# Reordering first transfers, pads, weights, statistics and copies in a routed expert kernel

### What is the reference?

```python
def reference(x, adj, W, a, Wr, br, W1, b1, W2, b2):      # x (32, 256, 128), adj (256, 256)
    n = layernorm(x)
    h = n @ W
    e = leaky_relu((h @ a[:128])[:, :, None] + (h @ a[128:])[:, None, :], 0.2)
    att = softmax(where(adj > 0, e, -9e15))
    x = x + elu(att @ h)                                   # one graph of 256 nodes at a time
    t = layernorm(x).reshape(8192, 128)
    top, idx = top_k(t @ Wr + br, 2)                       # 64 experts
    gates = softmax(top)
    y = sum over the two experts of gate * (relu(t @ W1[e] + b1[e]) @ W2[e] + b2[e])
    return x + y
```

### Which lines change?

- The third transfer of x waits until adj has landed. The a vector is loaded after adj, b1 after Wr and br.
- Pads of the early region wait for x; pads of the late region are issued after the copies. Half of the weights (four parts, each now at twice the old number of graphs) is issued before the copies, half after the late pads.
- The copies are issued in a loop of 8 turns with 8 copies each, whose 8 source rows are read at once.
- The statistics of x for graphs 6 to 31 are computed four graphs a turn in turns 2 to 8, with bn_aggr, into a `mom` that has room for all graphs.
- The split of br and the copy of b1 (`route_bias`, with `route_setup` on TensorE) move from before the first turn into turns 1 and 2, and the waits for them into turns 2 and 6. ScalarE copies the first transposed x ahead of the rest.

```diff
...
                 body(u, False, False)
             body(TURNS - 1, False, True)
 
-        def word_of(engine, word, most):
-            return nc.values_load(word, engines=(engine,), min_val=0, max_val=most,
-                                  skip_runtime_bounds_check_because="the plan bounds each word that it writes")
-
         def within(r, least, most):
             return nc.s_assert_within(r, least, most,
                                       skip_runtime_bounds_check_because="the branch taken bounds it")
...
         @block.sync
         def _(sp):
             for q, (first, last) in enumerate(zip(X_TILES, X_TILES[1:])):
+                if q == len(X_TILES) - 2:
+                    sp.wait_ge(adj_in, 16 * GT)
                 sp.dma_start(x_all[:, first:last, :], x_v[:, first:last, :]).then_inc(x_in[q], 16)
 
-            sp.wait_ge(fill_done, FILLS)
-            for pads in (pads_a, pads_b):
-                sp.dma_start(pads, pad[:, None, :].to_broadcast([P, NE, ROW])).then_inc(pads_out, 16)
-
-            for q in range(W_PARTS):
+            def load_weights(q):
                 e = slice(q * NE // W_PARTS, (q + 1) * NE // W_PARTS)
-                sp.wait_ge(o_done, 2 * q + 1)
+                every = NG // W_PARTS
+                sp.wait_ge(o_done, every * q + every // 2)
                 sp.dma_start(w1b[:, e, 0:HID], W1[e].rearrange("e d n -> d e n")).then_inc(w1_in, 16)
-                sp.wait_ge(o_done, 2 * q + 2)
+                sp.wait_ge(o_done, every * q + every)
                 for c in range(HC):
                     sp.dma_start(w2[:, e, c, :], W2[e, c * P:(c + 1) * P, :].rearrange("e n d -> n e d"))\
                       .then_inc(w2_in, 16)
 
+            def load_pads(pads):
+                sp.dma_start(pads, pad[:, None, :].to_broadcast([P, NE, ROW])).then_inc(pads_out, 16)
+
+            sp.wait_ge(fill_done, FILLS)
+            sp.wait_ge(x_in[-1], 16)
+            load_pads(pads_a)
+            for q in range(W_PARTS // 2):
+                load_weights(q)
+
             sp.wait_ge(left_done, 1)
-            sp.wait_ge(pads_out, 32)
+            sp.wait_ge(pads_out, 16)
             for i in range(NR):
                 sp.wait_ge(scattered[i], GT * TOPK * 16 * MID // NR)
-            with sp.Fori(0, NE, 1) as e:
-                r = word_of(mybir.EngineType.SP, left_src[0:1, bass.ds(e, 1)], NE * REG_A - P)
-                sp.dma_start(xs_b[bass.ds(e * REG_B + PAD_B - P, P), :], xs_a[bass.ds(r, P), :])\
-                  .then_inc(copied, 16)
+            with sp.Fori(0, NE // UN, 1) as v:
+                source = words_of(mybir.EngineType.SP, left_src[0:1, bass.ds(v * UN, UN)], NE * REG_A - P)
+                for k in range(UN):
+                    sp.dma_start(xs_b[bass.ds(v * (UN * REG_B) + k * REG_B + PAD_B - P, P), :],
+                                 xs_a[bass.ds(source[k], P), :]).then_inc(copied, 16)
+
+            load_pads(pads_b)
+            for q in range(W_PARTS // 2, W_PARTS):
+                load_weights(q)
 
             b2_flat = b2.rearrange("e d -> (e d)")
 
...
         @block.scalar
         def _(act):
             act.dma_start(w_sb[:, 0:D], W).then_inc(w_in, 16)
-            with nc.allow_non_contiguous_dma(reason="256 words of a vector, laid on the partitions"):
-                act.dma_start(a_sb[:, :], a.rearrange("(t f) o -> f (t o)", t=2)).then_inc(w_in, 16)
             for i in range(GT):
                 act.dma_start(adj_sb[:, GT * i:GT * i + GT],
                               adj[i * P:(i + 1) * P, :].rearrange("p (b n) -> p b n", b=2)).then_inc(adj_in, 16)
-            act.dma_start(b1_sb, b1).then_inc(b1_in, 16)
+            with nc.allow_non_contiguous_dma(reason="256 words of a vector, laid on the partitions"):
+                act.dma_start(a_sb[:, :], a.rearrange("(t f) o -> f (t o)", t=2)).then_inc(a_in, 16)
             act.dma_start(wr_sb, Wr).then_inc(route_in, 16)
             act.dma_start(br_sb, br.rearrange("(o e) -> o e", o=1)).then_inc(route_in, 16)
+            act.dma_start(b1_sb, b1).then_inc(b1_in, 16)
             nc.scalar.preload_act_table_set("natural_log_exp_and_others")
 
             def head_y0(b):
...
 
             def log_var(g):
                 act.wait_ge(mom_done, g + 1)
-                nc.scalar.activation(logv[g % 2][:, kinds(g), :], mom[g % 2][:, kinds(g), :, 1], ACT.Ln,
+                if live(g + AHEAD_1):
+                    act.wait_ge(xmom_done, g // X_STEP + 1)
+                nc.scalar.activation(logv[g % 2][:, kinds(g), :], mom[:, g, kinds(g), :, 1], ACT.Ln,
                                      bias=eps[:, 0:1]).then_inc(log_done, 1)
 
             def guess(g):
...
                 wait_past(act, lg_done, g - 1)
                 nc.scalar.copy(xn2T[g % 2], ps_x2T).then_inc(xn2T_done, 1)
 
+            copy_xT(0)
             head_y0(0)
             act.wait_ge(fill_done, FILLS)
             for n in range(NG + 6):
...
             dve.wait_ge(mask_pre, 1)
             nc.vector.tensor_scalar(mask.rearrange("p i (b n) -> p (i b) n", b=2), edge, -NEG_BIG, None, ALU.mult)\
                 .then_inc(mask_done, 1)
-            dve.wait_ge(route_in, 16 * 2)
-            nc.vector.tensor_copy(br_parts[0], br_sb).then_inc(br_done, 1)
-            dve.wait_ge(br_done, 1)
-            nc.vector.tensor_tensor(br_sb, br_sb, br_parts[0], ALU.subtract).then_inc(br_done, 1)
-            dve.wait_ge(br_done, 2)
-            nc.vector.tensor_copy(br_parts[1], br_sb).then_inc(br_done, 1)
-            dve.wait_ge(br_done, 3)
-            nc.vector.tensor_tensor(br_parts[2], br_sb, br_parts[1], ALU.subtract).then_inc(br_done, 1)
-            dve.wait_ge(b1_ps, 1)
-            nc.vector.tensor_copy(w1b[:, :, HID:WB].rearrange("p e c -> p c e"),
-                                  ps_b1.rearrange("p (c e) -> p c e", c=HC)).then_inc(b1_done, 1)
-            dve.wait_ge(mask_done, 1)
-
-            def x_stats(g):
-                x_arrived(dve, g)
-                for i in range(GT):
-                    ins = nc.vector.bn_stats(stats_x[g % 2][:, i, :], x_all[:, g * GT + i, :])
+            def route_bias():
+                dve.wait_ge(route_in, 16 * 2)
+                nc.vector.tensor_copy(br_parts[0], br_sb).then_inc(br_done, 1)
+                dve.wait_ge(br_done, 1)
+                nc.vector.tensor_tensor(br_sb, br_sb, br_parts[0], ALU.subtract).then_inc(br_done, 1)
+                dve.wait_ge(br_done, 2)
+                nc.vector.tensor_copy(br_parts[1], br_sb).then_inc(br_done, 1)
+                dve.wait_ge(br_done, 3)
+                nc.vector.tensor_tensor(br_parts[2], br_sb, br_parts[1], ALU.subtract).then_inc(br_done, 1)
+                dve.wait_ge(b1_ps, 1)
+                nc.vector.tensor_copy(w1b[:, :, HID:WB].rearrange("p e c -> p c e"),
+                                      ps_b1.rearrange("p (c e) -> p c e", c=HC)).then_inc(b1_done, 1)
+
+            def x_moments(graphs):
+                x_arrived(dve, graphs[0])
+                for j, g in enumerate(graphs):
+                    for i in range(GT):
+                        ins = nc.vector.bn_stats(stats_x[:, j * GT + i, :], x_all[:, g * GT + i, :])
                 ins.then_inc(xstats_done, 1)
+                dve.wait_ge(xstats_done, (graphs[0] - AHEAD_1) // X_STEP + 1)
+                for j, g in enumerate(graphs):
+                    for i in range(GT):
+                        ins = nc.vector.bn_aggr(mom[:, g - AHEAD_1, 1, i, :], stats_x[:, j * GT + i, :])
+                ins.then_inc(xmom_done, 1)
 
             def top_score(g):
                 dve.wait_ge(relu_done, g + 1)
...
                 if n == 0:
                     head_stats(1)
                     head_mom(1)
-                if n >= 2 and live(n + 4):
-                    x_stats(n + 4)
+                if n == 1:
+                    route_bias()
+                if n >= 2 and live(AHEAD_1 + X_STEP * (n - 2)):
+                    first = AHEAD_1 + X_STEP * (n - 2)
+                    x_moments(range(first, min(first + X_STEP, NG)))
                 if live(n - 2):
                     residual(n - 2)
                 if live(n - 4):
...
 
             pe.wait_ge(consts, 1)
             turn_x(0)
-            pe.wait_ge(w_in, 32)
+            pe.wait_ge(w_in, 16)
             pe.wait_ge(fill_done, 1)
             mm(ps_wm, mean_w, w_sb[:, 0:D], start=True, stop=True).then_inc(wm_ps, 1)
             pe.wait_ge(wc_done, 1)
             nc.tensor.transpose(ps_wT, w_sb[:, 0:D], ident[:, :]).then_inc(wT_ps, 1)
             pe.wait_ge(wT_sb, 1)
+            pe.wait_ge(a_in, 16)
             mm(ps_wa, wT, a_sb[:, :], start=True, stop=True).then_inc(wa_ps, 1)
-            pe.wait_ge(b1_in, 16)
-            for c in range(HC):
-                ins = nc.tensor.transpose(ps_b1[:, c * NE:(c + 1) * NE], b1_sb[:, c * P:(c + 1) * P],
-                                          ident[0:NE, 0:NE])
-            ins.then_inc(b1_ps, 1)
```

(49 more changed lines are left out.)

### Where does the old version spend its time?

The page is one execution under the profiler, slowest core; times in us unless marked ns, Lnnn a source line. Parts: engine busy times, 40 slices in busy tenths (PEclk is TensorE's granted clock), DMA queues, the critical chain, the costliest instruction groups (busy, mean ns, idle before and its releaser), DMA issues.

```text
span 542.0 us, 14362 instructions
## 1 busy us (share of the span) xinstructions
PE 395.5 (73%) x3154; PEld 355.7 (66%) x3155; DVE 410.1 (76%) x2177; ACT 270.7 (50%) x838; POOL 322.6 (60%) x343
## 2 busy tenths in 40 slices
PE   2699898898999874028988888888889889882000
PEld 1588787787887753028887887887879778781000
DVE  3489999998999985427877776776858677771797
ACT  1498888886788831004554554454435545451000
POOL 1006777777677767106777777777767777775000
PEclk9999999998999955559999999999979999997555
DMA  8999999971333333553333333343333333221997
GB/s 240 272 241 238 288 326 341 341 231 52 90 97 97 104 97 96 168 223 84 98 97 89 101 97 88 91 102 93 88 81 93 95 84 70 55 47 20 353 348 209
DMA packets 102709, 81.64 MB, mean 151 GB/s; under 512 B 11337, under 2 KB 95514, under 8 KB 102418
## 3 DMA queue, kind: packets, MB, share of 16 engines
q1 hardware_dynamic: 91248, 63.72, 44.9%
q0 software_dynamic: 10240, 17.09, 9.9%
q10 hardware_dynamic: 1186, 0.43, 0.4%
HBM read 51.28 MB, written 38.40 MB: 165 GB/s over the span
## 4 chain that ended last, share of the span: by engine, by line
DVE 27%; issue 23%; DMA 15%; SPq 13%; DVEq 7%; POOL 6%; PE 5%; ACT 2%; POOLq 1%; ACTq 1%
DMA expert_results<-tok,dest 10%; SPq L331 8%; DVEq L253 5%; POOL expert_results L420 4%; SPq L265 3%; DVE x_all L920 3%; DVE x_all L925 3%; POOL early_rows L412 2%; DMA tok<-early_rows 2%; PE bank L1082 2%; DVE tok L908 2%; DVE b2b L627 2%; DVE wide L873 2%; DMA b2b<-L_ffn_br 2%; SPq L329 2%
## 5 line engine op out<-in xcount | busy, mean ns | idle before, releaser
L420 POOL DMA_INDIRECT expert_results<-tok,dest x192 | 189.8, 988 | 88.5 <-issue 59.5
L1082 PE MATMUL bank<-wide 128*128 128x128 f32 x768 | 126.3, 288 | 29.3 <-DVE wide L873 29.3
L1082 PEld LDWEIGHTS bank<-wide 128*128 128x128 f32 x768 | 103.7, 196 | 37.0 <-DVE wide L873 35.6
L1100 PE MATMUL bank<-w,wide 128*128 x768 | 122.2, 283 | 5.3 <-issue 4.8
L1100 PEld LDWEIGHTS bank<-w,wide 128*128 128x128 f32 x768 | 102.9, 195 | 10.7 <-issue 10.6
L412 POOL DMA_INDIRECT early_rows<-tok,dest x64 | 66.9, 1045 | 60.6 <-DVE dest L737 46.0
L550 ACT ACTIVATE wide<-bank,rden 128x128 f32<-128x128 f32 x192 | 60.1, 364 | 85.5 <-PE bank L1082 82.2
L550 ACT ACTIVATE wide<-bank,negmax 128x128 f32<-128x128 f32 x192 | 60.1, 364 | 71.8 <-PE bank L1082 71.8
L412 POOL DMA_INDIRECT late_rows<-tok,dest x64 | 64.0, 999 | 25.0 <-issue 14.8
L908 DVE TENSOR_TENSOR tok<-bank,b2b 128x128 f32<-128x128 f32 x192 | 55.2, 287 | 29.7 <-DMA expert_results<-tok,dest 27.4
L865 DVE COPY wide<-bank 128x128 f32<-128x128 f32 x192 | 54.6, 284 | 24.0 <-PE bank L1075 17.3
(11 more groups left out here) (165 smaller groups left out, 690.8 us busy)
## 6 DMA issues: line engine op xcount, KB each, us to landing
tok<-late_rows SPq DMA_DIRECT2D x130, 66.0 KB
w1b<-L_ffn_W SPq DMA_DIRECT2D x8, 1024.0 KB, 10.6
w<-L_ffn_W SPq DMA_DIRECT2D x16, 512.0 KB
w1b<-expert_results SPq DMA_DIRECT2D x8, 1024.0 KB, 11.9
early_rows<-b2b SPq DMA_DIRECT2D x1, 4224.0 KB, 35.5
late_rows<-b2b SPq DMA_DIRECT2D x1, 4224.0 KB, 44.3
late_rows<-early_rows SPq DMA_DIRECT2D x64, 66.0 KB
out<-x_all SPq DMA_DIRECT2D x8, 512.0 KB, 5.9
```

Of the source, the lines that this page charges most:

```text
L420: pool.indirect_dma_start(out=ys, out_offset=bass.IndirectOffsetOnAxis(ap=ydest[k], axis=0), in_=yout[k % NB], in_offset=None, bounds_chec ...
L1082: ins = mm(f_h[q][:, c, :], wbuf[q][:, c * P:(c + 1) * P], xT[q], start=True, stop=True)
L1100: ins = mm(f_y[k % NB], hT[k % 2][:, c, :], w2[:, bass.ds(e[k], 1), c, :], start=(c == 0), stop=(c == HC - 1))
```

### How fast was the old version?

| | us |
|---|---|
| time, median of 3 runs (544.22 to 545.12) | 544.86 |
| time of the profiled execution | 544.43 |
| span of its trace | 542.0 |
| VectorE busy over the span | 410.1 |
| TensorE matmul busy over the span | 395.5 |
| GpSimd busy over the span | 322.6 |
| ScalarE busy over the span | 270.7 |
| start of the last scatter of the first half | 129.15 |
| issue of the first copy between the regions | 132.68 |
| issue of the pads of the early region, and until they land | 2.84, 35.5 |
| issue of the pads of the late region, and until they land | 16.31, 44.3 |

### Faster or slower?

Change in run time: +5.0%.

The changed kernel took 571.37 us (median of 4 runs, 570.31 to 572.41) against 544.54 us before: ratio 1.0498, 95% interval 1.047 to 1.0527. It is about 27 us slower. The span of its profiled execution is 568.2 us.

What follows compares the result with a forecast made beforehand. Routing turns' pace and SyncE's one transfer queue were taken to bind up to the expert stage; the gain on the copies is given back behind them, the rest shifts about +2 to +3 us, giving 547.0 us, range 537 to 553.

Steps and rivals of the forecast that it cites:

- ramp ahead of the first turn: Before the routing turns: first project matmul, at 14.99 us behind the copy of b1, should start near 9, saving about 6 us.
- ramp turns longer by the statistics: Routing stage's ramp: seven turns carry 2.3 us of statistics each on VectorE, estimated 11 us longer in all.
- a graph in steady turns: Steady routing turns: four scatters back to back need 5.04 us instead of 5.54, GpSimd takes over, saving about 0.45 a turn.
- end of the routing stage: End of the routing stage: savings and the longer ramp together come to about -3 us.
- 64 copies by eights: SyncE's queue: copies, 1.43 us each before, estimated at 50 us by eights, ending near 183 instead of 224.
- pads, half the weights, b2 and first tile behind them: SyncE's queue after the copies: 18 + 26 + 12 = 56 us, nearer 59 beside scatters; first tile lands near 242.
- The rival that the prediction named: SyncE's queue: copies take 45 us, half weights and pads drain faster, first tile near 231, time 537 us; faster 0.38.

### Why was the prediction wrong: the way was right, the size was not?

**Main cause.** Moving the pads of the late region and half of the weights behind the 64 copies put 12.7 MB into SyncE's queue at the moment when the expert stage could have started. The plan's table was complete at 220.5 us, the copies were issued by 203.0, and the first tile landed at 264.5. With these transfers put back ahead of the copies and all else left changed, the expert stage's first transpose started at 223.5 us instead of 264.6 and the kernel took 528.0 us instead of 571.4; with the late transfers alone added to the kernel before, it took 588.2 (one run) instead of 545.1. So the new order costs 43 us, and the rest of the change, on its own, saves 17.

The queue's order shows in two numbers: the first tile's transfer took 11.81 us from issue to landing in the changed kernel, behind b2, and a tile's took 1.97 us where no large transfer was left ahead of it. The Trainium skill, "DMA: Bandwidth & Descriptors", section "Queues, rings and completion order", says that each DMA engine consumes the descriptors of one ring in ring order; these two numbers agree.

**The prediction's sum.** It forecast 547 us, 2 to 3 us slower, from a first tile at 242 us instead of 238.8, and gave "slower" a chance of 0.49. That the tile would wait in the queue was right; that it came out slower was, at that chance, about a coin's throw. The tile landed at 264.5. Term by term (the ramp is the first turns of the routing stage, in which its pipeline fills; the projection is its first matmul with W):

| step | predicted | measured |
|---|---|---|
| ramp ahead of the first turn | 6 us saved | 7.0 (projection at 8.01 instead of 14.99) |
| ramp turns longer by the statistics | 11 us | 13.4: from the projection to the first scatter 34.8 instead of 27.5 us, the next four graphs 27.9 instead of 21.9 |
| a graph in steady turns | 5.04 us | 5.05 |
| end of the routing stage | 3 us earlier | 4.0 earlier |
| 64 copies by eights | 50 us, to 183 us | 67.7 us, from 135.3 to 203.0 us |
| pads, half the weights, b2 and first tile behind them | 59 us | 61.5 us |

**The step that failed** is the duration of the copies, 50 us by an estimate: it measured 67.7, and with their start 2.6 us later than the sum allowed they ended 20 us late. Everything behind them in the queue shifted by that much, which is 20 of the 22.5 us by which the tile's landing was missed. The rival that the prediction named, copies in 45 us and a time of 537 us, erred the same way. The prediction gives no working for the 50 us, which are 0.78 us a copy. The changed kernel's chain within the copies shows what a turn of eight costs (L254 reads the eight source rows, L337 issues a copy):

```profile
152.22 1.70 SPq L254
...
154.19 0.53 SPq L337
...
154.99 0.52 SPq L337
...
159.69 0.52 SPq L337
...
160.62 1.72 SPq L254
```

From one read to the next it is 8.40 us: 1.97 from the read to the first issue, then a copy every 0.78 to 0.80 us, 0.52 to 0.53 of it its issue, and 0.41 from the last issue to the next read. So 0.78 us is right for a copy within a turn, and 50 us leave no room for the 2.1 us that the read and the loop's end add to each turn. Seven times 2.1 us, and about 2 us for three issues that took 1.1 to 1.3, make 17 of the missing 17.7. SyncE's reads of eight words in the changed kernel (minimum, median and maximum in ns, first and last start):

```profile
L254 SPq TENSOR_LOAD <-tile_r x24: 522/527/714, 251.8 to 502.8; - x24
L254 SPq TENSOR_LOAD <-b2b x8: 1694/1751/1897, 133.1 to 194.9; - x8
```

The same read of eight words takes 0.53 us from the tile table (`tile_r`) and 1.75 us from the table of source rows (in `b2b`). Before the change only the first could be seen, 0.56 us just after the last copy; at that price a turn would take 7.2 us and the 64 copies about 57 us, an estimate from these rows, so this read alone does not account for the 50. Why the two differ stays open. The old loop read single words in 0.27 us, so the reads of eight from this place saved only 0.05 us a copy (0.27 against 1.75 / 8 = 0.22). Most of what the larger loop saves, from 92.2 / 64 = 1.44 to 67.7 / 64 = 1.06 us a copy, is the loop's own overhead: from the end of one issue to the next read it was 0.37 us for every copy in the old loop, and it is 0.41 us for every eight in the new one.

**The sum itself was fragile.** It was the difference of 41 us gained on the copies and 44 us added behind them (59 instead of the 15 from the last copy to the first tile), so an error of a third in the copies was several times the small rest. A safer reading starts from the floor: when could the first tile land if nothing stood in the queue? In the kernel before the table was complete at 224.5 and the last copy landed at 226.5, so faster copies could gain 2 us there and, with b2 loaded in time, about 9 more, and no more; the copies by eights alone took 534.6 us, 10.5 less. Everything issued behind the copies comes on top of that floor as soon as it outlasts the routing stage.

**What the other parts did.** The new ramp and statistics alone made no measurable difference (544.3 us, ratio 0.9967 to 1.0005): the table came 4 us earlier and waited for single copies until 228. Together with the copies by eights, and the old order of transfers, they were worth another 6.6 us (528.0 against 534.6). The pads alone ahead again left 548.1 us (one run). With the new ramp and statistics, early pads and weights cost the routing stage nothing: with 286 instead of 142 GB/s between 45 and 130 us VectorE was busy 84.06 instead of 84.05 us, and the last scatter of the first half started at 130.38 instead of 130.53, that of the whole stage at 214.07 instead of 214.18. With the old ramp, the one run with the late transfers alone reached its last scatter at 216.06 instead of 218.17; up to the last scatter of the first half, while the early transfers ran, the two were level (129.08 and 129.15), and what made the 2 us behind it stays open.

### What carries over to other kernels?

Large loads belong where the transfer engines are idle and the compute engines are not, as early as their buffers allow; spreading them later only pays if the trace shows that they slow something down where they are. For each transfer issued from an in-order queue, ask what will be issued behind it, and add its drain time to the first transfer of the next stage. Where a forecast is the difference of two large terms, work out from the trace the earliest time at which the next stage can start with nothing in the way, and size each term by a row of the same operation on the same data, not by one that looks alike; a loop's term has the read and the loop's end of each turn in it, and not only its body.

### What did the runs show of the hardware?

The scatters on GpSimd were shorter in every kernel whose statistics of x had left the steady turns of VectorE, whatever the traffic. The mean of the first half's 64 was 1,045 ns in the kernel before, 1,027 with the late transfers alone and 1,024 with the copies by eights alone, all with the old statistics; it was 967 in the changed kernel and 968 with the early transfers put back, at twice the traffic. What lengthens a scatter is not shown: of the 30 that took over 1.05 us between 60 and 196 us in the kernel before, 12 ran beside the statistics of x; and of the 25 that ran beside VectorE's search for the top two, 19 were among the 30, while none of 26 was that long in the changed kernel. The prediction had counted 0.96 us for a scatter in steady turns, as late in the kernel before, and that held: hence the 5.05 us a graph.
